# Cross attention with quantised weights: half of the transposed weights evacuated by ScalarE as 255 minus the clipped weight

**Profile.** One profiled execution on the slowest core, in us unless ns is written; L12 is line 12 of the kernel. 1 busy time (PEld: TensorE's weight loads), 2 busy tenths in 40 slices (PEclk: granted clock), 3 DMA queues, 4 the chain that ended last, 5 costly groups with the idle time before them and its releaser, 6 DMA issues.

```text
span 464.2 us, 9135 instructions
## 1 busy us (share of the span) xinstructions
PE 348.9 (75%) x3235; PEld 219.2 (47%) x3235; DVE 324.1 (70%) x607; ACT 248.3 (53%) x562; POOL 136.5 (29%) x185
## 2 busy tenths in 40 slices
PE   3887786777778643535689769787989997788686
PEld 2344554544455532324646534344444544556564
DVE  4898999899999788899554736876570214846441
ACT  2486778788769514244243330015558884777542
POOL 4065565688567714133200430000000000000000
PEclk9898879899878755655699978979799999999999
DMA  7419430000000000000000486600000000000001
GB/s 202 121 49 274 142 93 11 0 4 0 2 1 2 0 1 0 1 0 1 0 2 1 124 169 176 128 10 1 1 2 8 1 1 2 1 1 1 1 0 47
DMA packets 16506, 18.41 MB, mean 40 GB/s; under 512 B 1404, under 2 KB 15918, under 8 KB 16174
## 3 DMA queue, kind: packets, MB, share of 16 engines
q1 hardware_dynamic: 16452, 17.89, 14.6%
q10 hardware_dynamic: 16, 0.00, 0.0%
HBM read 9.43 MB, written 3.77 MB: 28 GB/s over the span
## 4 chain that ended last, share of the span: by engine, by line
PE 42%; DVE 32%; issue 12%; ACT 8%; POOL 4%; DVEq 1%; ACTq 0%; POOLq 0%
DVE nmax L1426 7%; PE ps L1161 4%; PE ps L1146 4%; DVE nm L1599 3%; PE ps L1055 3%; PE ps L816 3%; DVE xmax L1517 3%; DVE share L1439 3%; ACT arena L581 3%; PE ps L1125 3%; PE ps L1101 2%; DVE xhat L1349 2%; DVE xsum L1527 2%; PE ps L811 2%; PE ps L1235 2%
## 5 line engine op out<-in xcount | busy, mean ns | idle before, releaser
L423 POOL TENSOR_SCALAR share<-arena,prec 128x512 f16<-128x512 f32 x128 | 89.6, 700 | 57.8 <-ACT prec L573 51.7
L581 ACT ACTIVATE arena<-ps,nmax 128x512 f32<-128x512 f32 x128 | 86.8, 684 | 31.3 <-DVE nmax L1426 31.1
L1426 DVE TENSOR_REDUCE nmax<-ps 128x2 f32<-128x1024 f32 x64 | 77.8, 1215 | 5.2 <-PE ps L909 4.8
L410 POOL TENSOR_TENSOR rstd<-vareps,neghalf 128x4 f32<-128x4 f32 x12 | 12.1, 1011 | 198.0 <-DVE vareps L1342 197.9
L909 PE MATMUL ps<-k_st,q_st 128*128 128x512 bf16 x128 | 50.4, 428 | 9.9 <-ACT arena L581 8.4
L922 PE MATMUL ps<-ident,share 128*128 128x128 f16 x512 | 45.0, 239 | 5.2 <-POOL share L423 4.9
L922 PEld LDWEIGHTS ps<-ident,share 128*128 128x128 f16 x512 | 37.7, 108 | 16.3 <-issue 7.0
L1439 DVE TENSOR_SCALAR share<-ps 128x1024 bf16<-128x1024 f16 x64 | 43.4, 679 | 2.5 <-PE ps L922 2.4
L1641 DVE TENSOR_REDUCE nm<-ps 128x128 f32 (+1 forms) x64 | 28.9, 488 | 14.7 <-PE ps L1127 14.6
L934 PE MATMUL ps<-vi,share 128*128 128x8 bf16 x512 | 23.2, 169 | 18.2 <-DVE share L1439 17.3
L703 ACT ACTIVATE arena<-ps 128x512 f32<-128x512 f32 x32 | 19.2, 599 | 28.4 <-PE ps L1148 28.2
(11 more groups left out here) (194 smaller groups left out, 698.8 us busy)
## 6 DMA issues: line engine op xcount, KB each, us to landing
q_st<-scr_q SPq DMA_DIRECT2D x6, 384.0 KB
k_st<-scr_k SPq DMA_DIRECT2D x6, 384.0 KB
k_st<-zeros SPq DMA_DIRECT2D x1, 2048.0 KB, 12.3
k_st<-zeros SPq DMA_DIRECT2D x1, 1536.0 KB, 8.0
scr_i<-q_st SPq DMA_DIRECT2D x2, 384.0 KB, 2.6
scr_k<-share SPq DMA_DIRECT2D x5, 128.0 KB, 2.4
scr_k<-arena SPq DMA_DIRECT2D x5, 128.0 KB, 6.3
x<-in_x SPq DMA_DIRECT2D x2, 256.0 KB, 3.0
```

Source lines behind the costliest of these rows:

```text
L423: w = pool.tensor_scalar(p16[:, r, j, q, :], pexp[:, r, j, q, :], prec[:, j, q:q + 1], H16, ALU.mult, ALU.add)
L581: nc.scalar.activation(pexp[:, r, j, q, :], ps[:, 2 * j + q, :], ACT.Exp, bias=nmax[:, j, q:q + 1], accum_out=psums[:, j, q:q + 1]).then_i ...
L1426: nc.vector.tensor_reduce(nmax[:, j, :], ps[:, 2 * j:2 * j + 2, :], AX.X, ALU.max, negate=True)\
```

**Timings so far.**

| what | value |
|---|---|
| profiled execution, time | 465.88 us |
| its span | 464.2 us |
| PE busy | 348.9 us (75%) |
| DVE busy | 324.1 us (70%) |
| ACT busy | 248.3 us (53%) |
| POOL busy | 136.5 us (29%) |
| L1517 maximum of a tile, DVE | 1432 ns |
| L1522 subtraction, DVE | 1442 ns |
| L1527 row sums, DVE | 1425 ns |
| L628 exponential, ACT | 1320 ns |
| L634 rounding copy, ACT | 1228 ns |
| L474 multiplication, POOL | 2247 ns |
| four score products L962, PE | 0.44 us |
| 202 to 208 us: DVE, PE, ACT, POOL busy | 5.89, 2.89, 2.71, 2.25 of 6.00 us |
| 202 to 208 us: granted TensorE clock | 0.50 |

**Task.**

```python
B, M, D, H = 2, 77, 128, 16        # 512 tokens, so 8 tiles of 128 rows
def _fq(x, delta, zp, n_bits):
    xi = round(x / delta) + zp
    xq = clip(xi, 0.0, 2.0 ** n_bits - 1.0)
    return (xq - zp) * delta
sim = einsum('bhid,bhjd->bhij', _fq(q, dq, 128.0, 8), _fq(k, dk, 128.0, 8)) * SCALE
attn = softmax(sim, axis=-1)
out = einsum('bhij,bhjd->bhid', _fq(attn, dw, 0.0, 8), _fq(v, dv, 128.0, 8))
```

**Change tried.** The multiplication of the row sums by the weights' step is dropped, and the rounding copy scales by the reciprocal of the step instead. The 16 transposes signal in two halves of eight heads, each with its own PSUM bank. VectorE copies and clips the first half as before. ScalarE copies the second half as relu(1024 + 255 - t), which is 255 minus the clipped weight. For the second half TensorE multiplies by negated values, added onto a product of 255 with the values. The negated values are one more copy on ScalarE, made once; the 255s and the bias are two fills on GpSimd, made once.

```diff
--- before.py
+++ after.py
@@ -40,6 +40,9 @@
 EPS0, EPS1 = 1e-5, 1e-6
 RND = 1.5 * 2.0 ** 23
 H16 = 1024.0
+TOP = 255.0
+TOP2 = struct.unpack("<f", struct.pack("<HH", 0x437F, 0x437F))[0]
+HV = 8
 BIG = 1.0e30
 PARTS = 3
 DATA = PARTS * PARTS * DH
@@ -147,6 +150,8 @@
         k2T = sb("k2T", [P, B * M], BF16)
         k2bd = sb("k2bd", [P, B, G4, M], BF16)
         v2i = sb("v2i", [M, B, P], BF16)
+        v2n = sb("v2n", [M, B, P], BF16)
+        top = sb("top", [M, P], BF16)
         kT1 = sb("kT1", [P, B * M])
         k1bd = sb("k1bd", [P, B, G4, M])
         v1x = sb("v1x", [M, B * H * VE + 32])
@@ -155,9 +160,9 @@
                                   for k in range(5))
         xpr, xnr = (xp0, xp1), (xn0, xn1)
         x16 = sb("x16", [P, H, M], FP16)
+        above = sb("above", [P, 1])
         xmax = sb("xmax", [P, H])
-        xsum = sb("xsum", [P, H])
-        xtmp = sb("xtmp", [P, H])
+        xsum = sb("xsum", [P, 2, H])
         xrec = sb("xrec", [P, 2, H])
         xpT1 = sb("xpT1", [M, H * P])
         xpT = xpT1[:, 0:H * P // 2].bitcast(BF16)
@@ -217,8 +222,9 @@
         ctx_T = sem("ctx_T")
         ctx_Ts = sem("ctx_Ts")
 
-        x_scores, x_max, x_sub, x_exp, x_chain, x_norm, x_16, x_T, x_evac, x_pv = (sem("x_" + n) for n in
-            ["scores", "max", "sub", "exp", "chain", "norm", "16", "T", "evac", "pv"])
+        x_scores, x_max, x_sub, x_exp, x_chain, x_norm, x_16, x_T0, x_T1, x_pv = (sem("x_" + n) for n in
+            ["scores", "max", "sub", "exp", "chain", "norm", "16", "T0", "T1", "pv"])
+        x_evac0, x_evac1, c_top, c_neg = (sem(n) for n in ["x_evac0", "x_evac1", "c_top", "c_neg"])
         y_scores, y_max, y_sub, y_exp, y_T, y_evac, y_pv, y_ox, y_oT, y_rec, y_norm = (sem("y_" + n) for n in
             ["scores", "max", "sub", "exp", "T", "evac", "pv", "ox", "oT", "rec", "norm"])
 
@@ -427,6 +433,8 @@
             rstd_of(0)
             rstd_of(1)
             pool.memset(v1x[:], 1.0).then_inc(k_rest, 1)
+            pool.memset(top[:].bitcast(F32), TOP2).then_inc(c_top, 1)
+            pool.memset(above[:], H16 + TOP).then_inc(c_top, 1)
 
             def l1_constants():
                 pool.memset(mask_qk[:], 0.0).then_inc(k_rest, 1)
@@ -467,7 +475,7 @@
             l1_constants()
 
             def normalise(v, r):
-                pool.wait_ge(x_chain, 3 * v + 3)
+                pool.wait_ge(x_chain, 2 * v + 2)
                 if not (isinstance(v, int) and v < 2):
                     pool.wait_ge(x_16, v - 1)
                 pool.nop(nofuse=True)
@@ -609,6 +617,9 @@
                     context_copy()
                 if i == 12:
                     integers(7, k2T[:], width=B * M)
+                    act.wait_ge(qclip, 8)
+                    nc.scalar.activation(v2n[:].rearrange("m b n -> m (b n)"), qt2[0:M, 0:B * P], ACT.Copy,
+                                         bias=RND, scale=-1.0).then_inc(c_neg, 1)
                     integers(8, v2i[:].rearrange("m b n -> m (b n)"), rows=M, width=B * P)
                 if i == 15:
                     kv1_copies()
@@ -630,27 +641,45 @@
             def cross_16(v, r):
                 act.wait_ge(x_norm, v + 1)
                 if not (isinstance(v, int) and v == 0):
-                    act.wait_ge(x_T, v)
-                nc.scalar.activation(x16[:], xnr[r], ACT.Copy, bias=H16).then_inc(x_16, 1)
+                    act.wait_ge(x_T1, v)
+                nc.scalar.activation(x16[:], xnr[r], ACT.Copy, bias=H16, scale=rscal[:, 7:8]).then_inc(x_16, 1)
+
+            def from_top(v, half):
+                made, done = (x_T0, x_evac0) if half == 0 else (x_T1, x_evac1)
+                act.wait_ge(made, v + 1)
+                if not (isinstance(v, int) and v == 0):
+                    act.wait_ge(x_pv, v)
+                nc.scalar.activation(xpT[:, half * (H // 2) * P:(half + 1) * (H // 2) * P],
+                                     ps[0:M, 4 + half, :].bitcast(FP16), ACT.Relu, bias=above[0:M, :], scale=-1.0)\
+                    .then_inc(done, 1)
+
+            def cross_top(v):
+                for half in range(HV // 8, 2):
+                    from_top(v, half)
 
 
             out_T(1)
+            act.wait_ge(c_top, 2)
             cross_exp(0, 0)
             cross_exp(1, 1)
             cross_16(0, 0)
             cross_exp(2, 0)
+            cross_top(0)
             cross_16(1, 1)
             norm_out(3)
             cross_exp(3, 1)
             integers(10, qi[:, feat(1)])
+            cross_top(1)
             cross_16(2, 0)
             with act.Fori(2, NB) as k:
-                cross_exp(2 * k, 0)
-                cross_16(2 * k - 1, 1)
-                cross_exp(2 * k + 1, 1)
-                cross_16(2 * k, 0)
+                for r in range(2):
+                    cross_exp(2 * k + r, r)
+                    cross_top(2 * k + r - 2)
+                    cross_16(2 * k + r - 1, 1 - r)
             out_T(2)
+            cross_top(B * NB - 2)
             cross_16(B * NB - 1, 1)
+            cross_top(B * NB - 1)
             norm_out(4)
             out_T(3)
             for b in range(B):
@@ -964,18 +993,28 @@
 
             def cross_T(v):
                 pe.wait_ge(x_16, v + 1)
-                if v:
-                    pe.wait_ge(x_evac, v)
-                for h in range(H):
-                    t = pe.transpose(bank16(4 + h // 8)[0:M, (h % 8) * P:(h % 8 + 1) * P], x16[:, h, :], ident16[:])
-                t.then_inc(x_T, 1)
+                for half, (free, made) in enumerate(((x_evac0, x_T0), (x_evac1, x_T1))):
+                    if v:
+                        pe.wait_ge(free, v)
+                    for h in range(8 * half, 8 * half + 8):
+                        t = pe.transpose(bank16(4 + half)[0:M, (h % 8) * P:(h % 8 + 1) * P], x16[:, h, :], ident16[:])
+                    t.then_inc(made, 1)
 
             def cross_pv(v):
-                pe.wait_ge(x_evac, v + 1)
-                for h in range(H):
-                    at = (v % NB) * P + h * DH
-                    t = mm(ps[:, 6 + v // NB, at:at + DH], xpT[:, h * P:(h + 1) * P],
-                           v2i[:, v // NB, h * DH:(h + 1) * DH], start=True, stop=True)
+                b = v // NB
+                row = (v % NB) * P
+                if v == 0:
+                    pe.wait_ge(c_top, 2)
+                    pe.wait_ge(c_neg, 1)
+                for half, made in enumerate((x_evac0, x_evac1)):
+                    if half == HV // 8:
+                        mm(ps[:, 6 + b, row + HV * DH:row + P], top[:], v2i[:, b, HV * DH:P], start=True, stop=False)
+                    pe.wait_ge(made, v + 1)
+                    for h in range(8 * half, 8 * half + 8):
+                        at = row + h * DH
+                        vals = v2n if h >= HV else v2i
+                        t = mm(ps[:, 6 + b, at:at + DH], xpT[:, h * P:(h + 1) * P],
+                               vals[:, b, h * DH:(h + 1) * DH], start=(h < HV), stop=(h < HV or h == H - 1))
                 t.then_inc(x_pv, 1)
 
 
@@ -1524,20 +1563,17 @@
             def cross_rec(v, r):
 
                 dve.wait_ge(x_exp, v + 1)
-                nc.vector.tensor_reduce(xsum[:], xpr[r], AX.X, ALU.add).then_inc(x_chain, 1)
-                dve.wait_ge(x_chain, 3 * v + 1)
-                ts(xtmp[:], xsum[:], scal[:, 7:8], None, ALU.mult).then_inc(x_chain, 1)
-                dve.wait_ge(x_chain, 3 * v + 2)
+                nc.vector.tensor_reduce(xsum[:, r, :], xpr[r], AX.X, ALU.add).then_inc(x_chain, 1)
+                dve.wait_ge(x_chain, 2 * v + 1)
                 if not (isinstance(v, int) and v < 2):
                     dve.wait_ge(x_norm, v - 1)
-                nc.vector.reciprocal(xrec[:, r, :], xtmp[:]).then_inc(x_chain, 1)
+                nc.vector.reciprocal(xrec[:, r, :], xsum[:, r, :]).then_inc(x_chain, 1)
 
             def cross_evac(v):
-                dve.wait_ge(x_T, v + 1)
+                dve.wait_ge(x_T0, v + 1)
                 if not (isinstance(v, int) and v == 0):
                     dve.wait_ge(x_pv, v)
-                ts(xpT.rearrange("m (k n) -> m k n", k=2), ps[0:M, 4:6, :].bitcast(FP16), H16, 255.0,
-                   ALU.subtract, ALU.min).then_inc(x_evac, 1)
+                ts(xpT[:, 0:HV * P], ps[0:M, 4, :].bitcast(FP16), H16, TOP, ALU.subtract, ALU.min).then_inc(x_evac0, 1)
 
             def cross_step(v, r, full=True):
                 shifted(v, x_scores, x_max, x_exp, x_sub)
```

**Forecast.** The prediction took VectorE to bound the kernel where the change acts, at 5.84 us a tile. Gains of 1.6 + 2.4 + 0.8 less 0.3 us made 4.5 us, giving 462.5 us, range 459.5 to 465.5.

**After the run.** New time over old: 0.994, so faster.

The kernel after takes 464.36 us in the median of 16 runs (461.50 to 466.81), the kernel before 467.00 us in 16 runs beside it (463.65 to 469.52): 2.64 us less, a ratio (after over before) of 0.994 with a 95% interval of 0.9918 to 0.9962. The time lies inside the predicted range of 459.5 to 465.5; the gain is 0.6 of the 4.5 us that were forecast.

A forecast was written before the change was run, and what follows sets the result against it.

The forecast's parts named there:

- the loop: Loop over tiles in the first layer's cross attention: four tiles gain 4 x 0.4 = 1.6 us, not 3.2.
- ahead of the loop: Chain before the tile loop: half copy starts 0.97 us sooner, small multiplies gone, a second copy halved; gain 2.4 us.
- the end: Tail of the stage after the tile loop: one small multiply gone and a halved copy; gain 0.8 us.
- extra work: Early in the kernel: a copy of the negated values and two fills; costs at most 0.3 us.
- VectorE's own tile: VectorE's work per tile would fall from 5.84 us by 0.27 and 0.54 to 5.0 us, not all paid out.
- a ring through GpSimd, ScalarE and TensorE: Scores of tile v+3 issue behind transposes of tile v, closing a two-tile cycle: 10.9 us, 5.45 a tile.
- The feared case: ScalarE's half copy delays each next rounding copy 1.05 us against 0.81 saved: 8 x 0.24 us longer, 468.9 us; slower: 0.06.

**Why the time came inside the range and the gain was smaller than forecast.**

**The main cause.** The change takes some 0.8 us from VectorE in each of eight tiles, and the stage got 2.81 us shorter; the kernel took 464.36 us where it took 467.00. 1.99 us came in the loop over tiles 4 to 7, where VectorE bound the kernel; 0.81 us ahead of the loop; nothing behind it. The gain fell short of the forecast 4.5 us mainly ahead of the loop: two operations of VectorE that moved forward ran into a multiplication on GpSimd and stood until it ended, which cost 1.55 us. With the small multiply alone removed the stage was 1.06 us shorter, with the halved copy alone 1.24 us. In the loop the two parts add up (0.72 and 1.29 us against 1.99); ahead of it they do not (0.44 and 0.00 us against 0.81).

That the time fell inside the range is in part the range's width, since 459.5 to 465.5 us allowed for a gain of 1.5 to 7.5 us, and in part misses that went both ways. The loop gave 0.4 us more than its forecast, the part ahead 1.6 us less, the end 0.8 us less, and the 0.3 us put on extra work was not seen.

**The loop: the mechanism was right.** The forecast was that VectorE's own tile falls to 5.0 us, but that a ring through GpSimd, ScalarE and TensorE holds two tiles to 10.9 us. It measured 5.10 us and 10.82 us. With the scores of two tiles issued ahead of the transposes that they had queued behind, each tile took 5.08 us. The gain was put at 1.6 us, with 5.45 us for each of four tiles, and was 1.99. The three tiles that start in the stretch came after 5.10, 5.72 and 5.09 us where they had come after 5.90, 5.84 and 5.89, so the ring's wait fell into it only once.

**Ahead of the loop: the step that failed.** The prediction gave this part 2.4 us, from a copy that starts and ends sooner, small multiplies gone, and a second halved copy. It put nothing on what the operations behind the copies would meet. The copy did end 1.56 us sooner, counted from the maximum of tile 1: 0.85 us from starting after eight transposes (put at 0.97; they took 1.09 us of the 1.94 for all), 0.53 from its own half, 0.27 from the small multiply, less 0.09 for a longer rounding copy. But the operations behind it could not use it. The four operations of the layer norm took 2.12 us in place of 1.10, and a clip of the queries 1.52 us in place of 0.99. Both now ran further into GpSimd's 2.25 us multiplication of a tile, and the norm's first operation ended 0.08 and the clip 0.28 us behind its end. These 1.02 + 0.53 = 1.55 us are nearly the whole difference between 2.4 and 0.81 us. The clip had been held in the kernel before too: it ended 0.28 us behind the multiplication there as well, and took 0.43 us where it began after one, with GpSimd held back.

Experiments bear it out. With the halved copy alone this part gained nothing at all (14.39 + 8.78 us, as before) and the norm's first operation took 1.71 us, until 0.08 us after GpSimd's end. With GpSimd made to wait for the layer norm the four operations took 1.11 us, though ScalarE's half copy ran right across them. So it was GpSimd, not ScalarE's added work. What the part did gain is what moved GpSimd's end: the small multiplies that stood ahead of its start. From the maximum of tile 1 to the start of GpSimd's multiplication of that tile it was 9.62 us before, 9.62 with the halved copy alone and 9.08 with the whole change; the maximum of tile 3 came 0.54 us sooner with the whole change, too.

The Trainium skill, "SBUF — State Buffer", section "Who interferes with whom", has it that VectorE and GpSimd share a pair of ports, and that a `tensor_scalar` in a mode that uses both ports and a GpSimd operation block each other whole, whichever comes second. The traces agree: 1,347 ns in place of 336, until GpSimd's end. They differ in one thing: from that end it took 0.08 us more and not the whole 336 ns. They do not show the port.

**The end of the stage: mis-sized.** The part from the reciprocal of tile 6 to the output was put at 0.8 us, for a small multiply and a halved copy, and gave 0.01 us. The small multiply of tile 6 stands ahead of this part and is counted with the loop; that of tile 7 is not on the chain that ended last. The copy of the last tile did shrink from 1.22 to 0.69 us, but before it had just covered GpSimd's 1.01 us for the norm's reciprocal root, and now VectorE waits for that. Before, then after:

```profile
226.28 1.22 DVE L1539 TENSOR_SCALAR xpT<-ps 77x2048 bf16<-77x2048 f16 x1
226.44 1.01 POOL L410 TENSOR_TENSOR rstd<-vareps,neghalf 128x4 f32<-128x4 f32 x1 [3.76 <-DVE vareps L1342]
227.49 1.11 DVE L1349 TENSOR_SCALAR xhat<-x,mv,rstd 128x128 f32<-128x128 f32 x4
```

```profile
223.00 0.69 DVE L1576 TENSOR_SCALAR xpT<-ps 77x1024 bf16<-77x1024 f16 x1
223.16 1.01 POOL L416 TENSOR_TENSOR rstd<-vareps,neghalf 128x4 f32<-128x4 f32 x1 [4.44 <-DVE vareps L1381]
224.21 1.12 DVE L1388 TENSOR_SCALAR xhat<-x,mv,rstd 128x128 f32<-128x128 f32 x4 [0.53 <-POOL rstd L416]
```

With the halved copy alone this part took 13.93 us against 13.88 before, so the halved copy gives nothing here. That the reciprocal root is what swallows it is read from the traces; no run tested it.

**ScalarE: sized right.** The half copy was estimated at 1.05 us and took 1.11. The feared case was that it holds back each next rounding copy. In the loop it did not: ScalarE stood idle 0.59 to 1.74 us before each rounding copy, waiting for GpSimd. Outside the loop it did so twice. The rounding copies of tiles 2 and 7 began 1.85 and 1.52 us after GpSimd had finished, directly behind a half copy; neither lies on the chain that ended last. The 0.3 us for extra work early is not resolved: the stretch ahead of the stage varies by more than that between traces.

**What to carry to other kernels.**

Work taken from an engine is paid out only until the next thing that ends near it: look in the timeline at what runs beside the freed moment. Here two `tensor_scalar` operations of VectorE on SBUF that moved forward into a GpSimd multiplication were held until its end, so in that stretch it was GpSimd's end that had to be moved. Other operations of VectorE were not held, so each has to be read from its own row. For a software pipeline, add up the ring over all engines, in the order in which each queue issues, beside the busiest engine's own tile; the larger sets the pace.

**What the runs showed of the hardware that was not expected.**

A VectorE `tensor_scalar` of 128x128 fp32 in SBUF took 336 ns alone and 1,347 or 1,712 ns beside a GpSimd multiplication, ending 0.08 us behind it. One of 128x512 took 0.43 us alone and ended 0.28 us behind, both with the whole change and before. Both figures are shorter than the operations alone, so when GpSimd ended less than the whole operation was left to do. VectorE's maximum out of PSUM kept its time wholly inside such a multiplication: 1.42 us from 198.04, GpSimd's from 197.75 to 200.00. So did its row sums of SBUF tensors, with the whole change:

```profile
213.60 2.25 POOL L482 TENSOR_TENSOR arena<-arena,xrec 128x1232 f32<-128x1232 f32 x1 [2.79 <-DVE xrec L1570]
214.59 1.42 DVE L1566 TENSOR_REDUCE xsum<-arena 128x16 f32<-128x1232 f32 x1
```

The sums began 0.99 us into the multiplication and took their usual 1.42 us.

It goes the other way too, in one trace. With GpSimd's multiplication made to start at 185.24, 0.13 us behind the start of a VectorE addition of two SBUF tensors (185.11 to 185.80), it took 2.67 us in place of 2.25:

```profile
185.24 2.67 POOL L482 TENSOR_TENSOR arena<-arena,xrec 128x1232 f32<-128x1232 f32 x1 [3.42 <-DVE xhat L1389]
```

The rounding copy on ScalarE took 1.32 us with its scale read from a column of SBUF and 1.23 us with none, so moving the step into it cost 0.09 us a tile in the ring. The Trainium skill, "ScalarE: Activation LUTs", section "What ACT_TABLE_LOAD costs", puts a pointer operand at about 93 ns; the traces agree.
